# Adding a carried recurrent state through PSUM, by a matmul with a row of ones, instead of on GpSimd

### Which function is being tuned?

```python
xn = _layernorm(x, axis=-1)
s = _L0_attn_ref(xn, Wq, Wk, Wg1, Wg2, Wv, Wg, bg, Wo)
g = _silu(_L0_ffn_ref(xn, router_w, w1, w2))
x = x + s * g
...
def step(state, inp):          # inside the attention, per token
    qq, kk, vv, gg = inp
    state = state * gg[..., None] + kk[..., :, None] * vv[..., None, :]
    out = jnp.einsum('bhd,bhde->bhe', qq, state)
    return (state, out)
```

### What was edited?

The join on GpSimd goes. The product of the second tile stays open in PSUM, and a second matmul, with the row of 128 ones as weights and the carry row (1x512, fp32) as moving data, accumulates the carry into every row of state_ps. TensorE waits for carry_done ahead of it. VectorE's next write of carry waits for that state product in place of the join.

```diff
-            def join(b, s):
-
-                wait(pool, carry_done, 2 * b + s + 1)
-                wait(pool, kv_done, 4 * b + 3 + s)
-                pool.tensor_tensor(kv[2 * s + 1][0:1, :], kv[2 * s + 1][0:1, :], carry[s][:, :],
-                                   ALU.add).then_inc(kv_joined, 1)
...
-                    if at(-1) and e in (1, 2):
-                        join(m, e - 1)
...
-                wait(dve, kv_joined, 2 * (b - 1) + s + 1)
+                wait(dve, state_done, 4 * (b - 1) + s + 3)
...
-                    wait(pe, kv_joined, 2 * b + i - 1)
-                    pe.matmul(state_ps[:, :], tri[1][:, :], kv[ORDER[i]][:, :], start=True, stop=True).then_inc(state_done, 1)
+                    pe.matmul(state_ps[:, :], tri[1][:, :], kv[ORDER[i]][:, :], start=True, stop=False)
+                    wait(pe, carry_done, 2 * b + i - 1)
+                    pe.matmul(state_ps[:, :], ones_row[:, :], carry[i - 2][:, :], start=False, stop=True).then_inc(state_done, 1)
```

More of the change, by code:

```diff
@@ L133, in gla_moe_kernel @@
         kv_done, state_done, carry_done = sem("kv_done"), sem("state_done"), sem("carry_done")
-        kv_joined, decayed = sem("kv_joined"), sem("decayed")
+        decayed = sem("decayed")
         qs_done, o_done, o_sq_done, o_var_done, o_ve_done, o_ln_done, o_r_done = (
```

### What did one profiled run look like?

One profiled execution on the slowest core, in us unless ns is written; L12 is line 12 of the kernel. 1 busy time (PEld: TensorE's weight loads), 2 busy tenths in 40 slices (PEclk: granted clock), 3 DMA queues, 4 the chain that ended last, 5 costly groups with the idle time before them and its releaser, 6 DMA issues.

```text
span 654.3 us, 14841 instructions
## 1 busy us (share of the span) xinstructions
PE 508.2 (78%) x4486; PEld 333.5 (51%) x4486; DVE 566.9 (87%) x1484; ACT 449.0 (69%) x904; POOL 400.0 (61%) x348
## 2 busy tenths in 40 slices
PE   1279797997878788878879788787879978887731
PEld 1026464655555455545556456554546655555521
DVE  2267999998999799889999899998999989999970
ACT  2488788685858778594967769585786858595630
POOL 2037757575675757566485656657575756858640
PEclk9979999898989999899999999899998989999985
DMA  4210000010100101010010101010010101010100
GB/s 127 67 33 22 14 2 2 5 44 5 34 18 20 31 5 43 1 36 14 21 28 15 35 1 36 13 32 20 16 32 4 43 3 35 1 32 2 32 8 27
DMA packets 28027, 15.58 MB, mean 24 GB/s; under 512 B 1465, under 2 KB 27458, under 8 KB 27970
## 3 DMA queue, kind: packets, MB, share of 16 engines
q1 hardware_dynamic: 27970, 14.96, 8.4%
HBM read 10.76 MB, written 4.19 MB: 23 GB/s over the span
## 4 chain that ended last, share of the span: by engine, by line
DVE 45%; issue 21%; PE 14%; ACT 11%; SPq 3%; DVEq 2%; POOL 2%; DMA 1%; ACTq 0%; POOLq 0%
DVE acc L640 12%; DVE h_lo L624 7%; PE state_ps L780 4%; ACT h_act L344 3%; ACT h_hi L343 3%; DVE fin L649 2%; PE y_ps L729 2%; PE y_ps L731 2%; DVE stats L486 2%; DVE qs L582 2%; PE y_ps L730 2%; DVE o L591 2%; DVEq L159 2%; PE misc_ps L837 2%; DVE pick L540 2%
## 5 line engine op out<-in xcount | busy, mean ns | idle before, releaser
L729 PE MATMUL y_ps<-w_hi,h_hi 128*128 128x128 f16 x1024 | 182.1, 222 | 92.3 <-DVE acc L640 83.4
L276 POOL TENSOR_TENSOR h_lo<-h_act,h_hi 128x512 f16<-128x512 f32 x128 | 159.6, 1247 | 113.5 <-ACT h_act L344 113.5
L731 PE MATMUL y_ps<-w_hi,h_lo 128*128 128x128 f16 x1024 | 182.7, 222 | 0.0
L730 PE MATMUL y_ps<-w_lo,h_hi 128*128 128x128 f16 x1024 | 182.3, 222 | 0.0
L729 PEld LDWEIGHTS y_ps<-w_hi,h_hi 128*128 128x128 f16 x1024 | 101.2, 99 | 134.8 <-issue 81.5
L343 ACT ACTIVATE h_hi<-h_ps 128x512 f16<-128x512 f32 x256 | 159.4, 622 | 6.7 <-PE h_ps L731 3.7
L344 ACT ACTIVATE h_act<-h_ps 128x512 f32<-128x512 f32 x256 | 161.4, 630 | 0.0
L640 DVE SCALAR_TENSOR_TENSOR acc<-y_ps,mix,acc 128x128 f32<-128x128 f32 x448 | 124.9, 338 | 12.0 <-issue 11.9
L730 PEld LDWEIGHTS y_ps<-w_lo,h_hi 128*128 128x128 f16 x1024 | 101.4, 99 | 5.2
L731 PEld LDWEIGHTS y_ps<-w_hi,h_lo 128*128 128x128 f16 x1024 | 101.7, 99 | 0.0
L624 DVE TENSOR_TENSOR h_lo<-h_act,h_hi 128x512 f16<-128x512 f32 x128 | 92.7, 724 | 9.3 <-ACT h_act L344 8.9
(11 more groups left out here) (115 smaller groups left out, 899.1 us busy)
## 6 DMA issues: line engine op xcount, KB each, us to landing
x_in<-in_L_attn_inputs_dram SPq DMA_DIRECT2D x16, 128.0 KB
x_res<-in_L_attn_inputs_dram SPq DMA_DIRECT2D x16, 128.0 KB
out_dram<-y_out SPq DMA_DIRECT2D x16, 128.0 KB
x_in<-in_L_attn_inputs_dram SPq DMA_DIRECT2D x16, 127.0 KB
x_res<-in_L_attn_inputs_dram SPq DMA_DIRECT2D x16, 127.0 KB
out_dram<-y_out SPq DMA_DIRECT2D x16, 127.0 KB
w_raw<-in_L_ffn_w_dram SPq DMA_DIRECT2D x1, 1024.0 KB, 5.5
x_in<-in_L_attn_inputs_dram SPq DMA_DIRECT2D x16, 1.0 KB
```

Source lines behind the costliest of these rows:

```text
L276: pool.tensor_tensor(h_lo[e % 4][1][:, :], h[:, :], h_hi[e % 4][1][:, :], ALU.subtract).then_inc(lo_done[1], 1)
L729: pe.matmul(dst, a_hi, b_hi, start=start, stop=False)
L730: pe.matmul(dst, a_hi, b_lo, start=False, stop=False)
L731: return pe.matmul(dst, a_lo, b_hi, start=False, stop=stop)
```

### What were the times without the change?

| quantity | value |
|---|---|
| time, median of three runs (lowest, highest) | 655.42 us (655.28, 655.98) |
| span of the profiled execution | 654.3 us |
| VectorE (DVE) busy | 566.9 us, 87% |
| TensorE (PE) busy | 508.2 us, 78% |
| ScalarE (ACT) busy | 449.0 us, 69% |
| GpSimd (POOL) busy | 400.0 us, 61% |
| of that the join of kv and carry, L268, x32 | 50.0 us, mean 1563 ns |
| TensorE idle until VectorE's acc, L640, released it | 83.4 us |
| GpSimd idle until ScalarE's h_act, L344, released it | 113.5 us |

### Faster or slower?

Slower: a run takes 0.7% more time than it did.

Slower, by less than forecast.

| | before, median | after, median | after / before, 95% interval |
|---|---|---|---|
| first chip, 16 runs each | 657.20 us | 665.88 us | 1.007 (1.0043 to 1.0098) |
| second chip, 7 and 4 runs | 656.16 us | 667.18 us | 1.018 (1.012 to 1.0237) |

What follows compares the result with a forecast made beforehand. VectorE was taken to bound the loop nearly everywhere, with TensorE's chain binding in part; almost nothing for the joins, and 22 us of added matmul waits less a quarter, gave 17 us: predicted 672 us, range 661 to 681.

Steps and rivals of the forecast that it cites:

- That VectorE bounds the loop, except where the state products of the second tiles fall, and that the chain runs on TensorE there: Third and fourth state matmuls' slots: VectorE busy 12.20 of 12.60 us, then 10.74 of 12.30, with TensorE's chain binding there.
- That a ones matmul takes 0.9 us or more, as long as the product with tri: Added TensorE matmul, two per block: 0.9 us or more each, as the tri product takes 0.93 to 1.49 us.
- That the added 32 matmuls make VectorE wait 2.8 us per two blocks, of which a quarter falls into gaps, 17 us in all: State products: 1.8 us in one block, 1.0 in the other; eight pairs 22 us, less a quarter in VectorE gaps, 17.
- That the join's removal is worth almost nothing, as GpSimd mostly waits afterwards: Taking 32 joins off GpSimd gains almost nothing, since GpSimd mostly waits for ScalarE afterwards.
- The strongest way to the other side, 650 us: 50 us of joins held back GpSimd's h_lo and slowed VectorE; TensorE hides the matmuls; 650 us, chance of faster 0.07.

### Why was the prediction wrong in size, and where the gain came from?

The main cause of the outcome is a cost and a gain that partly cancel: on one chip, taking the join off GpSimd gave 12.6 us (656.16 to 643.59), and adding the ones matmul then cost 23.6 us (643.59 to 667.18). The forecast saw only the cost, and that too small. With join and ones matmul each present or absent, that chip gave (median; ratio to the kernel before):

| | join on GpSimd | no join |
|---|---|---|
| no ones matmul | 656.16 us (the kernel before) | 643.59 us; 0.9795 (leaves the carry out) |
| ones matmul | 695.33 us; 1.0495 | 667.18 us; 1.018 (the changed kernel) |

- **That VectorE bounds the loop, except where the state products of the second tiles fall, and that the chain runs on TensorE there**: right. After the change VectorE waits for the state product 34.8 us instead of 3.6 over the span, and when the ones matmul was done twice 62.4 us.
- **That a ones matmul takes 0.9 us or more, as long as the product with tri**: right. It stood on the chain with 1.05 to 1.07 us though it has one row instead of 128, and doubled it cost another 33.0 us, 1.03 us each.
- **That the added 32 matmuls make VectorE wait 2.8 us per two blocks, of which a quarter falls into gaps, 17 us in all**: the total was too small. They cost 23.6 us without the join and 39.2 us beside it (25.2 and 32.5 us by the ratios). The waits per two blocks were nearly of the size foreseen, 3.1 us more than before: VectorE's reads of the state wait 1.15 us in the block in which it reads late, and 1.26 and 1.25 us in the other, where the kernel before had 0.39 and 0.18. But two such blocks are only 1.1 to 1.5 us longer with the ones matmul than without (75.0 to 75.2 us against 73.8 to 73.9), as VectorE is busy 2.6 to 2.9 us less in them. Why its instructions get shorter when it waits more was not tested. The rest of the cost lies at the start and end of the span and in the stretches in which TensorE's granted clock fell: its mean over the span is 0.943 with neither and 0.932 in the changed kernel. The forecast had no term for the clock, and why it is lower was not tested.
- **That the join's removal is worth almost nothing, as GpSimd mostly waits afterwards**: wrong, and this is the step that failed. GpSimd's slack was real: a memset of 1375 ns in each of the join's 32 places, 43.9 us in all, changed nothing (ratio 0.9793 with it, 0.9795 without). But the join cost time on VectorE, the engine that bounds the loop. Taken away alone it gave 12.6 us, with VectorE's busy time down from 566.9 to 555.0 us at the same 1484 instructions; two blocks went from 75.5 to 73.9 us, at the same granted clock of 0.98. The hold shows by instruction: a product of 32 elements per partition, with both inputs in SBUF, took 1.14 to 1.19 us beside the join, which reads SBUF, and 0.19 us beside the memset, which reads nothing, in nine places each; its mean fell from 792 to 286 ns without the join. VectorE's product with state_ps, which has one input in SBUF and one in PSUM, took its usual 0.67 us in the three places where it lay beside a join for 0.5 us. That the place of the inputs alone decides is not shown: p, with one input in SBUF, took 1.23 us beside a join once.
- **The strongest way to the other side, 650 us: that the joins hold back GpSimd's h_lo and slow VectorE beside them, while TensorE hides the matmuls**: it named the right mechanism, and dismissed it. The slowing of VectorE was true. The holding back of h_lo was not: the memset stood in the join's place for nearly as long (1375 against 1563 ns) and cost nothing. TensorE hid the matmuls only in part.

The two errors have opposite signs: 6.6 us of matmul too little (23.6 against 17), 12.6 us of relief not counted. That leaves a forecast of +17 us where +8.7 and +11.0 us were measured on the two chips by medians. The direction came out right because the larger term is the cost; that the total was off by less than the relief alone is luck.

How much the join costs beside the ones matmul stays open. The medians give 28.2 us and the ratios 20.7 us, against 12.6 and 13.5 us without the ones matmul, and each variant ran only four times. In the profiled run with both, two blocks without a long stretch at the lower clock took 75.7 and 76.6 us, only 0.5 to 1.6 us more than in the changed kernel; much of the rest lies where its six long stretches at the lower clock fall. Whether the join brings them on was not tested.

### What carries over to other kernels?

Before counting an instruction on an idle engine as free, look at the bounding engine's instructions beside it: where a small one takes as long as its neighbour on GpSimd, and its mean lies far above its fastest (792 ns against 190 here), moving or removing the neighbour can be worth time. If work goes to TensorE in exchange, do not count on TensorE's average idle time to hide it: here each 1.05 us matmul cost 0.7 us when first added and 1.03 us when doubled. Then look at where the time lies: in the middle of the loop, away from the long low-clock stretches, two blocks of the changed kernel take 75.0 to 75.2 us against 75.3 to 75.5 before, no more than before, though the whole kernel is 11.0 us slower. Here the exchange could only pay with an addition that costs less than the relief: without any addition, and so without the carry, the kernel stood at 643.6 us, 12.6 us below the kernel before.

### What did the runs show of the hardware that was not expected?

- One partition is enough for the hold. The join is one row, 1x512, and beside it a VectorE product over 128 partitions took 1.14 to 1.19 us instead of 0.19; in the trace of the kernel before it was itself stretched from 1.25 to 1.86 us in places. Which of the two is held varies: VectorE's h_lo, two inputs of 128x512, took its usual 0.67 us beside the join of 1.86 us, and 1.61 us beside a join of 1.26 us in the same trace.
- A GpSimd write of 128x1536 fp32, 1375 ns, 32 times, cost nothing measurable: ratio 0.9793 with it, 0.9795 without.
- The changed kernel's time spreads over 17 us (657.32 to 674.57) where that before spreads over 5 (655.27 to 659.93), and mostly follows the mean granted clock (0.943 in the shortest run, 0.920 in the longest). In one profiled run TensorE stood at 0.54 for 10.3 us in the middle of the loop, though its matmuls were busy all that time; those of 128 columns started 0.107 us apart there, against 0.056 us at 1.00; the blocks there took 39.62 and 38.76 us instead of 37.3 to 38.0. What sets such a stretch off was not tested.
